# Output-norm statistics on ScalarE, with the first and last chunk reordered, in a selective-scan kernel

### What is the reference?

```python
proj = x @ x_proj_w.T + x_proj_b                  # 64 + 16 + 16 columns
dt_r, Bm, C = split(proj)
dt = softplus(dt_r @ dt_proj_w.T + dt_proj_b)
dA = exp(dt * -exp(A_log));  dBX = (dt * x) * Bm  # [b, l, 256, 16]
# inclusive scan over l: s[l] = dA[l] * s[l-1] + dBX[l]
y = sum_n s[..., n] * C[..., n]
x = layernorm(x + y)
x = layernorm(x + x @ (ternary(weight) * alpha).T + bias)
```

### Which lines change?

Three things are done at once.

- The second norm's statistics leave VectorE (`bn_stats` on PSUM). ScalarE copies each of the pair's tiles from PSUM to `xs` with a running sum, scales the two sums to the negated mean, and squares the copies about that mean with a running sum. This stands in slots 12 and 15, ahead of the slot's decays; the normalising pass then reads `xs`. VectorE keeps the `shift` products. TensorE may overwrite the bank once the copies are made.
- First chunk: `b_diag` is built after all of `prep` rather than half of it in between; the first half of stream 0's decays is made between `prep` steps; the loads of the second half of u are issued earlier.
- Last chunk: unit 3's product is made on VectorE, and the two norms run in three groups of tiles (2, 1, 1) with `bn_stats`, `bn_aggr` and a subtract-and-multiply pass on VectorE; each group has its own PSUM bank, buffer and store. The old slots of two further chunks are gone.

```diff
-STATS = {5: (0, 0), 9: (0, 1), 12: (1, 0), 15: (1, 1)}
+STATS = {5: (0, 0), 9: (0, 1)}
+END = (slice(0, QT), slice(QT, QT + 1), slice(QT + 1, LT))
...
 # SyncE, first chunk
+            first_u_load(1, 0)
             c_load(first, 0, 1, None)
-            for part in range(PARTS):
-                first_u_load(1, part)
+            first_u_load(1, 1)
+            first_u_load(1, 2)
...
 # ScalarE
             def rstd_of(c, k, q):
...
+                    act.wait_ge(S["squares_ok"], c.times(LT, (q + 1) * QT))
+                    spread = squares[:, ts]
...
+            def out_stats(c, q):
+
+                ts = slice(q * QT, (q + 1) * QT)
+                act.wait_ge(S["ffn_ps"], c.times(LT, (q + 1) * QT))
+                act.wait_ge(S["v_ok"], preps(c) * 2)
+                if c.off:
+                    act.wait_ge(S["shift_ok"], c.times(4, q - 1))
+                for t in range(QT):
+                    tt = q * QT + t
+                    nc.scalar.activation(xs[c.par][:, tt, :], misc[q][:, t * D:(t + 1) * D], ACT.Identity,
+                                         accum_out=sums[:, tt:tt + 1]).then_inc(S["copied"], 1)
+                act.wait_ge(S["copied"], c.times(LT, (q + 1) * QT))
+                nc.scalar.activation(neg_mean[:, ts], sums[:, ts], ACT.Copy, scale=-1.0 / D).then_inc(S["mean_ok"], 1)
+                act.wait_ge(S["mean_ok"], c.times(2, q + 1))
+                for t in range(QT):
+                    tt = q * QT + t
+                    nc.scalar.activation(w_t[:, t, :], xs[c.par][:, tt, :], ACT.Square, bias=neg_mean[:, tt:tt + 1],
+                                         accum_out=squares[:, tt:tt + 1]).then_inc(S["squares_ok"], 1)
...
             def post(c, s, place):
...
+                if (s, place) == (12, 0):
+                    out_stats(c, 0)
+                    rstd_of(c, 1, 0)
                 if (s, place) == (12, 1):
                     xn_transposed(c, 1)
-                    rstd_of(c, 1, 0)
                 if (s, place) == (13, 1):
                     normalise_out(c, 0)
-                if (s, place) == (15, 1):
+                if (s, place) == (15, 0):
+                    out_stats(c, 1)
                     rstd_of(c, 1, 1)
...
+            between = {7: range(0, 2), 9: range(2, 5), 10: range(5, G)}
             for s in range(1, UPC):
                 for place in range(2):
                     prep(first, s, place)
+                if s == 7:
+                    act.wait_ge(S["aneg_ok"], 1)
+                    act.wait_ge(S["zero_ok"], 2)
+                if s in between:
+                    first_decays(slice(0, NLS // 2), between[s])
...
 # VectorE
-                nc.vector.scalar_tensor_tensor(shift[:, ts], stats[:, q, MEAN], -1.0, rstd[:, ts],
-                                               ALU.mult, ALU.mult).then_inc(S["shift_ok"], 1)
...
+                    nc.vector.tensor_tensor(shift[:, ts], neg_mean[:, ts], rstd[:, ts], ALU.mult).then_inc(S["shift_ok"], 1)
...
             for s in range(UPC):
                 for place in range(2):
                     prep(first, s, place)
-                if s == 5:
-                    first_diagonal(range(0, BL // 2))
-            first_diagonal(range(BL // 2, BL))
+            first_diagonal()
...
+            scan(end, 1)
+            shift_of(tail + -1, 1, 1)
+            add_past(end, 3)
+            scan(end, 3)
...
+            nc.vector.tensor_tensor(h[:], h[:], c_all[:, g // H, ls], ALU.mult).then_inc(S["end_prod"], 1)
+            end_stats_of(0, 0)
+            end_stats_of(0, 1)
+            end_norm(0, 0)
...
 # TensorE: project (and b_transposed in the same way)
-                        pe.wait_ge(S["out_ok"], c.times(LT, -3 * LT + QT))
+                        pe.wait_ge(S["copied"], c.times(LT, -3 * LT + QT))
...
+            end_transposed(0)
+            end_transposed(1)
+            end_ffn(0, 0)
+            end_transposed(2)
+            end_ffn(0, 1)
+            end_ffn(1, 0)
+            end_ffn(2, 0)
```

More of the change, by code:

```diff
@@ L182, in selective_scan_ternary_kernel @@
         shift = sb("shift", [P, LT])
+        sums = sb("sums", [P, LT])
+        squares = sb("squares", [P, LT])
+        neg_mean = sb("neg_mean", [P, LT])
+        end_stats = sb("end_stats", [P, 6, 6])
+        end_moments = sb("end_moments", [P, 6, 2])
+        end_rstd = sb("end_rstd", [P, 6, 2])
         dbx = [pb(f"dbx{k}", [P, G // GB, GB, LS]) for k in range(2)]
@@ L193, in selective_scan_ternary_kernel @@
             decay_ok decay0_ok scan_ok past_ok first_ok carry_ok dbx_ok prod_ok y_ok y_sum0 y_sum1
-            stats_ok lnv_ok rstd_ok shift_ok xn_ok xnt_ok out_ok""".split()
+            stats_ok lnv_ok rstd_ok shift_ok xn_ok xnt_ok out_ok copied mean_ok squares_ok
+            end_prod end_bn end_st end_ln end_rs end_xn end_tr end_xnt end_ffn end_out""".split()
         S = {n: sem(n) for n in names}
@@ L200, in selective_scan_ternary_kernel, with end_tiles, end_scalars @@
         u_out, u_in = [sem("u_out0"), sem("u_out1")], [sem("u_in0"), sem("u_in1")]
+        end, tail = Chunk(NCH), Chunk(NCH - 1)
+        spare = dbx[ring(end, 1, 2)][:, 0].rearrange("p g l -> p (g l)")
+        end_bank = [misc[0], misc[1], spare]
+        end_xnt_buf = [e_t[:, :, :].rearrange("p t d -> p (t d)").rearrange("p (h l) -> p h l", h=H),
+                       w_t[:, 0, :].rearrange("p (h l) -> p h l", h=H), w_t[:, 1, :].rearrange("p (h l) -> p h l", h=H)]
+        def end_tiles(g):
+            return range(END[g].start, END[g].stop)
+        def end_scalars(k, g, t):
+            m = 3 * k + g
+            mean = end_stats[:, m, 1 + 3 * t:2 + 3 * t] if g == 0 else end_moments[:, m, 0:1]
+            return mean, end_rstd[:, m, t:t + 1]
         block = ctx.enter_context(nc.Block())
@@ L352, in _ @@
             sp.wait_ge(S["zero1_ok"], 1)
-            for i in range(NCH + 2):
+            for i in range(NCH):
                 for s in range(UPC):
                     slot(Chunk(i), s)
-            sp.wait_ge(S["stored"], 16 * 2 * NCH)
+            store(tail + -1, 1)
+            for g, done in ((0, 2), (1, 3), (2, 4)):
+                sp.wait_ge(S["end_out"], done)
+                sp.dma_start(out[rows(tail, len(end_tiles(g)) * P, END[g].start * P), :].rearrange("(t p) d -> p t d", p=P),
+                             xs[tail.par][:, END[g], :]).then_inc(S["stored"], 16)
+            sp.wait_ge(S["stored"], 16 * (2 * NCH + 1))
             sp.wait_ge(S["c_out"], 16 * NCH)
@@ L431, in _, with first_decays @@
                 prep(first, s)
-            for i in range(NCH + 1):
-                for s in range(UPC if i < NCH else 4):
+            for i in range(NCH):
+                for s in range(UPC):
                     slot(Chunk(i), s)
+            slot(end, 1)
         @block.scalar
         def _(act):
-            def first_decays(steps):
-                for n in range(G):
+            def first_decays(steps, channels):
+                for n in channels:
                     nc.scalar.activation(decay[0][:, steps, n, 1:LS],
@@ L581, in rstd_of @@
                 m, ts = 2 * k + q, slice(q * QT, (q + 1) * QT)
-                act.wait_ge(S["stats_ok"], c.times(4, m + 1))
+                if k == 0:
+                    act.wait_ge(S["stats_ok"], c.times(2, m + 1))
+                    spread = stats[:, q, SQUARES]
+                else:
+                    act.wait_ge(S["squares_ok"], c.times(LT, (q + 1) * QT))
+                    spread = squares[:, ts]
                 if c.off or k:
                     act.wait_ge(S["shift_ok"], c.times(4, m - 1))
-                nc.scalar.activation(rstd[:, ts], stats[:, q, SQUARES], ACT.Ln, bias=eps_col[:], scale=1.0 / D).then_inc(S["lnv_ok"], 1)
+                nc.scalar.activation(rstd[:, ts], spread, ACT.Ln, bias=eps_col[:], scale=1.0 / D).then_inc(S["lnv_ok"], 1)
                 act.wait_ge(S["lnv_ok"], c.times(4, m + 1))
                 nc.scalar.activation(rstd[:, ts], rstd[:, ts], ACT.Exp, scale=-0.5).then_inc(S["rstd_ok"], 1)
+            def out_stats(c, q):
[15 more added lines that the diff above has]
+                                         accum_out=squares[:, tt:tt + 1]).then_inc(S["squares_ok"], 1)
             def normalise(c, q):
@@ L598, in normalise_out @@
                     tt = q * QT + t
-                    nc.scalar.activation(xs[c.par][:, tt, :], misc[q][:, t * D:(t + 1) * D], ACT.Identity,
+                    nc.scalar.activation(xs[c.par][:, tt, :], xs[c.par][:, tt, :], ACT.Identity,
                                          bias=shift[:, tt:tt + 1], scale=rstd[:, tt:tt + 1]).then_inc(S["out_ok"], 1)
@@ L679, in _, with end_root, end_xnt @@
                     prep(first, s, place)
-            act.wait_ge(S["aneg_ok"], 1)
-            act.wait_ge(S["zero_ok"], 2)
+                if s == 7:
[3 more added lines that the diff above has]
+                    first_decays(slice(0, NLS // 2), between[s])
             act.wait_ge(S["dtt_ok"], 2)
```

(133 more changed lines are left out.)

### Where does the old version spend its time?

One profiled execution on the slowest core, in us unless ns is written; L12 is line 12 of the kernel. 1 busy time (PEld: TensorE's weight loads), 2 busy tenths in 40 slices (PEclk: granted clock), 3 DMA queues, 4 the chain that ended last, 5 costly groups with the idle time before them and its releaser, 6 DMA issues.

```text
span 805.4 us, 19510 instructions
## 1 busy us (share of the span) xinstructions
PE 694.2 (86%) x7206; PEld 609.3 (76%) x7206; DVE 734.7 (91%) x790; ACT 595.4 (74%) x1181; POOL 683.7 (85%) x574
## 2 busy tenths in 40 slices
PE   5488889798998979798897979899897989989885
PEld 3277788687887868787787868788786887878773
DVE  5569999999999999999999999999999999999981
ACT  4676688778788777878887777877877787787523
POOL 2159999898989989898989989899998999999980
PEclk9979999999999999999999999999999999999996
DMA  4868586684958667494956758596674858666100
GB/s 109 175 199 213 153 186 201 156 233 99 233 160 211 181 164 223 117 244 126 220 176 153 219 134 216 156 218 188 158 217 126 210 164 207 189 157 198 32 27 27
DMA packets 190019, 136.47 MB, mean 169 GB/s; under 512 B 84898, under 2 KB 169700, under 8 KB 189924
## 3 DMA queue, kind: packets, MB, share of 16 engines
q1 hardware_dynamic: 188962, 134.42, 62.8%
q10 hardware_dynamic: 962, 0.80, 0.3%
HBM read 111.59 MB, written 23.59 MB: 168 GB/s over the span
## 4 chain that ended last, share of the span: by engine, by line
POOL 74%; issue 21%; PE 2%; POOLq 1%; ACT 1%; DMA 1%; DVE 0%; SPq 0%; ACTq 0%; DVEq 0%
POOL states L423 65%; POOL past L391 7%; POOL a_first L406 2%; POOL carry L396 1%; PE misc L1044 1%; DMA w_proj<-in_xproj_t 1%; PE misc L1086 0%; POOLq L390 0%; POOLq L134 0%; PE misc L1030 0%; PE y L932 0%; PE misc L970 0%; POOLq L422 0%; ACT e_t L607 0%; PE misc L1042 0%
## 5 line engine op out<-in xcount | busy, mean ns | idle before, releaser
L423 POOL TENSOR_TENSOR states<-states,c_all 128x1024 f32<-128x1024 f32 x256 | 605.5, 2367 | 20.9 <-DVE states L724 2.1
L724 DVE TENSOR_TENSOR_SCAN states<-decay,dbx 128x1024 f32<-128x1024 f32 x256 | 583.4, 2280 | 21.3 <-ACT decay L455 8.9
L455 ACT ACTIVATE decay<-dtt,a_neg 128x508 f32<-128x508 f32 x504 | 327.4, 711 | 0.0
L904 PE MATMUL dbx<-b_diag,u_stack 128*128 128x64 bf16 x4096 | 273.5, 246 | 18.4 <-DVE states L724 15.4
L932 PE MATMUL y<-ident,states 128*128 128x128 f32 x2048 | 271.7, 276 | 9.5 <-POOL states L423 5.9
L904 PEld LDWEIGHTS dbx<-b_diag,u_stack 128*128 128x128 bf16 x4096 | 247.9, 122 | 36.9 <-DVE states L724 22.2
L932 PEld LDWEIGHTS y<-ident,states 128*128 128x128 f32 x2048 | 236.2, 143 | 37.1 <-POOL states L423 14.3
L391 POOL TENSOR_TENSOR past<-a_first,states 128x8 f32<-128x8 f32 x192 | 53.7, 279 | 55.6 <-DVE states L724 54.5
L1044 PE MATMUL misc<-w_ffn,e_t 128*128 128x256 f32 x256 | 74.3, 413 | 0.0
L496 ACT ACTIVATE u_parts<-misc 128x512 bf16<-128x512 f32 x32 | 19.1, 596 | 55.8 <-PE misc L979 55.8
L585 ACT ACTIVATE rstd<-stats,eps_col 128x2 f32<-128x2 f32 x64 | 18.7, 292 | 56.3 <-DVE stats L788 56.3
(11 more groups left out here) (75 smaller groups left out, 546.2 us busy)
## 6 DMA issues: line engine op xcount, KB each, us to landing
c_all<-c_scr SPq DMA_DIRECT2D x128, 512.0 KB, 4.9
u_stack<-u_scr SPq DMA_DIRECT2D x256, 128.0 KB, 3.7
u_scr<-u_parts SPq DMA_DIRECT2D x30, 384.0 KB, 4.4
out_y<-xs SPq DMA_DIRECT2D x32, 256.0 KB, 3.3
xt<-in_x_t SPq DMA_DIRECT2D x14, 512.0 KB, 5.1
b_diag<-b_scr SPq DMA_DIRECT2D x240, 8.0 KB
b_scr<-b_parts SPq DMA_DIRECT2D x16, 128.0 KB, 2.0
u_scr<-u_parts SPq DMA_DIRECT2D x6, 128.0 KB, 1.9
```

The source lines that it names most:

```text
L423: nc.gpsimd.tensor_tensor(h[:], h[:], c_all[:, g // H, ls], ALU.mult).then_inc(S["prod_ok"], 1)
L455: nc.scalar.activation(decay[g][:, :, j, 1:LS], dtt[c.par][:, h, :].rearrange("p (s l) -> p s l", l=LS)[:, :, 1:LS], ACT.Exp, scale=a_neg[ ...
L724: nc.vector.tensor_tensor_scan(out=states[r][:].rearrange("p g l -> p (g l)"), data0=decay[g][:, ls].rearrange("p g l -> p (g l)"), data1= ...
L904: last = nc.tensor.matmul(dbx[r][:, b, :, k * BL:(k + 1) * BL].rearrange("p g l -> p l g"), u_stack[c.par][:, blk, h * P:(h + 1) * P], b_d ...
```

### How long did it take before?

| | before |
|---|---|
| median of 3 runs | 809.34 us (808.71 to 809.92) |
| profiled execution | 807.23 us, span 805.4 us |
| VectorE busy | 734.7 us (91%) |
| PE busy | 694.2 us (86%) |
| GpSimd busy | 683.7 us (85%) |
| ScalarE busy | 595.4 us (74%) |
| 100 to 700 us: VectorE, GpSimd, ScalarE busy | 577.25, 546.62, 475.18 us of 600 |

### Did it help?

The edit cost 2.0% of the run time.

| | before | after |
|---|---|---|
| median | 809.63 us (4 runs) | 825.6 us (825.12 to 826.72, 4 runs) |
| ratio | | 1.0199 (95%: 1.0182 to 1.0217) |
| span of the profiled execution | 805.4 us | 823.4 us |
| 100 to 700 us: VectorE, GpSimd, ScalarE busy | 577.25, 546.62, 475.18 us | 544.53, 522.20, 505.73 us |

What follows compares the result with a forecast made beforehand. VectorE was taken as the fuller engine, but in-order ScalarE would delay the next scan behind the statistics: 809.3 + 35 (14 boundaries at 2.5) - 15 (ends) = 829 us, range 802 to 846; slower 0.75.

Steps and rivals of the forecast that it cites:

- The main cause: ScalarE, in order: statistics ahead of decays the next scan needs and of slot 12's transposed copy; scan 3 to 5 us later.
- The loss per chunk: Chunk boundaries: scan 3 to 5 us later, about 1 us won back elsewhere; 2.5 us over 14 boundaries, +35 us.
- Its chain from the ffn's end to the scan: Slot 15 on ScalarE: copies, squares, accumulator reads, negated mean, logarithm, exponential and decays, about 4.9 us, scan at 411 us.
- the accumulator reads: ScalarE, second pair's statistics: four accumulator reads put at 0.75 us in the chain before the scan.
- The fuller engine: Steady state: VectorE, busy 577 of 600 us, is fuller than GpSimd; if its load alone counted, up to 19 us back.
- the prediction's way to the other side: Statistics fit ScalarE's idle time, scan not delayed, GpSimd bounds the chunk at some 45.7 us: 785 us; faster 0.22.
- The ends: First and last chunk: savings at head and end, together -15 us.
- At the head: First chunk: VectorE no longer builds half the diagonal before the second half of u; saves about 4 us.
- At the end: Last chunk: product and norms on VectorE, last group of one tile; saves about 9 us there, 2 us before it.

### Why the total came out right, and which steps did not

**The main cause, which the prediction named.** ScalarE runs its list in order, and the new statistics stand in it ahead of two things that others wait for: the decays of slot 15, which the next chunk's first scan needs, and the transposed copy of slot 12, which the ffn and the fill behind it on TensorE need. The chunk's period grew from 46.65 to 48.63 us, 28.1 us over 14 chunks of the trace. By slots, the scan-to-scan time rose by 1.54 us in slot 15 (the wait for decays, up to 2.7 us), by 0.76 us in slot 14 and by 0.26 us in slot 13 (the late fill), and fell by 0.48 us in slot 12 where VectorE's statistics had stood. With the second pair's statistics put behind the decays, nothing else removed, VectorE's waits for decays fell from 34.5 to 8.8 us in 600 us and the kernel took 815.69 us. With both pairs behind, it took 808.32 us, against 799.7 us with the first and last chunk changed and the statistics left on VectorE. The order is therefore the larger part of the loss, by mean periods 1.17 of 1.98 us a chunk, by medians (48.60, 46.98 and 46.63 us) 1.62. The remaining 0.8 us goes with the statistics on ScalarE even in the later places: VectorE's wait for an exponential in slot 2, which takes 0.33 us longer, and, in some chunks, a shift blocked behind GpSimd. The two places can't be priced one by one: with the first pair alone put behind, the kernel took 839.74 us, as the time won in slots 13 and 14 went largely into a longer wait for the decays (slot 15 took 5.37 us), and some chunks met the blocked shift or a TensorE clock of 1.2 GHz.

**The loss per chunk was over-sized.** The prediction had 2.5 us a chunk, 35 us; it was 2.0 us, 28 us. It had the scan 3 to 5 us later and about 1 us won back elsewhere; by the slots, 2.6 us were lost in slots 13 to 15 and 0.6 us won back in slots 12 and 2. Its chain from the ffn's end to the scan was 4.9 us long (its terms add up to 4.75); one chunk of the changed kernel's trace has 4.06 us (417.63 to 421.69). The term that was off is the accumulator reads, 0.75 us for four: they overlap the next pass. Two copies with their reads took 0.87 us from the first start to the negated mean (417.67 to 418.54), where copies alone were put at 1.0 us, and two squares with theirs 1.12 us (418.78 to 419.90).

**"The fuller engine" was the wrong reading.** The prediction began with VectorE as the fuller engine, busy 577 of 600 us, and priced its relief at up to 19 us if its load were all that counts. A chunk has two halves with different limits. The busy times of the kernel before in slots 2 to 9 and in slots 10 to 1 of one chunk (window, length, busy by engine, granted clock, DMA):

```profile
413.61:439.07 25.46, 20.86 (x242) 19.08 (x241) 24.41 (x26) 20.49 (x41) 22.01 (x20) 1.00 0.57 150
439.07:460.19 21.12, 21.12 (x215) 18.28 (x213) 20.30 (x22) 16.19 (x33) 20.08 (x15) 1.00 0.82 212
```

The columns are PE, PEld, DVE, ACT, POOL. GpSimd works 22.01 of 25.46 us in the first half and 20.08 of 21.12 us in the second, and half of the 1.04 us left there is gaps between its instructions. What GpSimd waits for VectorE, in the first half and then in the second, by the view of waits:

```profile
POOL past L391 <- DVE states L724: 2.3, 2, 1.3
POOL states L423 <- DVE states L724: 0.4, 1, 0.4
POOL carry L396 <- DVE states L724: 0.2, 1, 0.2
...
POOL past L391 <- DVE states L724: 0.5, 1, 0.5
```

2.9 us in slots 2 to 9, 0.5 us in slots 10 to 1: in the second half, where both output statistics stood, GpSimd was nearly never waiting for VectorE. With these two passes cut from 693 to 176 ns (8 of 256 columns) and nothing given to ScalarE, the median period stayed at 46.63 us, and GpSimd then ran through that half without a wait: eight products with what stands between them filled 21.10 us. So there was next to nothing to win from moving them, and the prediction's way to the other side (785 us, if ScalarE's idle time held the work) had no ground: even with both pairs placed behind, the kernel came to 808.32 us. TensorE's records also fill that half (21.12 of 21.12 us); its ends are modelled, and what would bind there with a faster GpSimd was not tried.

The Trainium skill's page "Perfetto Trace Analysis", section "Identifying the Most-Contended Engine", has one optimize the engine with the highest occupancy first; the kernel with the shortened passes speaks against it here, as 1.0 us a chunk less on the engine that was busy 96% of the time won nothing. Its section "Optimization Strategy" adds that the most-contended engine can change from one regime to the next, and the waits of GpSimd (2.9 and 0.5 us in the two windows) agree with that. The busy times of the windows don't show the change: in slots 10 to 1 VectorE, with 20.30 us, is still fuller than GpSimd, with 20.08 us.

**The ends gave 10.1 us, not 15.** At the head 4 us were forecast, since VectorE would no longer wait for the diagonal; it did go on 4.3 us earlier (20.57 rather than 24.88 us), but the first scan came 1.5 us earlier (33.34 rather than 34.84 us) and that of slot 2 in the second chunk 1.0 us. In the five other kernels with the same head that second scan started between 84.78 and 86.59 us (85.92 before the change), so a single trace doesn't settle this 1.0 us. The first fill waits for the loads of u_stack, and the queue that issues them is in order and takes 3.90 us for six of them (23.34 to 27.24), so the last two went out at 27.93 rather than 29.34 us. At the end 2 + 9 us were forecast and 2.1 + 7.0 measured. A part of the 7.0 is TensorE's clock. Busy times of the last 15.4 us of the span, first of the changed kernel, then of the kernel with the first and last chunk changed and the statistics on VectorE, in which the last scan is followed by 20.2 us (799.4 less 779.21), not 17.1:

```profile
808.00:823.40 15.40, 9.73 (x44) 6.71 (x44) 8.68 (x20) 4.69 (x18) 0.43 (x1) 0.88 0.15 52
```

```profile
784.00:799.40 15.40, 10.86 (x32) 6.34 (x30) 5.71 (x15) 3.91 (x14) 0.00 (x0) 0.61 0.10 34
```

The granted clock is a mean of 0.88 against 0.61 of the full speed of 2.4 GHz (half is 1.2 GHz); the first two groups of four ffn matmuls take 1.06 us each on the chain in the one and 2.00 us each in the other. In both the clock fell behind TensorE's longest wait for a product of that stretch (1.89 and 2.22 us).

**The sum.** 809.3 + 28.1 - 10.1 gives 827.3 from the parts of the traces, and 825.6 was measured; the traced execution of the kernel before was a short one (807.23 us). The prediction said 809.3 + 35 - 15 = 829. Two terms were too large by 7 and by 5 us, with opposite signs; that the total came out nearer than its steps is luck.

### What carries over to other kernels?

Before moving work off the fullest engine, cut the period into stages and ask in each whether anything waits for that engine; here VectorE was 96% busy, also in the half where GpSimd hardly ever waited for it, and 1.0 us a chunk less of it changed the median period by nothing. On an engine that runs in order, look first at what will stand behind the moved work: 2.7 us of statistics ahead of 1.3 us of decays turned idle ScalarE time into a 2.7 us wait of the scan. The remedy to try is the place in the list, and its worth ends where the next limit begins.

### What did the hardware show that was not expected?

A VectorE instruction on two elements a partition, both operands in SBUF, took from 0.13 to 2.35 us: where it started inside a product of GpSimd it ended with it (408.67 to 410.99 beside a product that ended at 410.98; 412.38 to 414.62 beside one that ended at 414.60). In the seven traces no shift that started outside a product took over 0.163 us, and all 112 that took over 0.17 us started inside one and ended within 0.03 us of a product's end. The scan behind it came that much later, and the kernel with the shortened statistics ran into it in every fourth chunk. The Trainium skill's page "SBUF — State Buffer", section "Who interferes with whom", states that a VectorE instruction with two SBUF inputs contends with a GpSimd instruction that reads SBUF, over a port pair that is an exclusive lock, and that the order of issue decides who blocks; by that rule a two-element shift waits for the rest of the product, and these traces agree. The scan, which reads dbx from PSUM beside the decays, kept its 2.28 us next to the products in every kernel here.

TensorE's granted clock also fell in the middle of a kernel: with the first pair's statistics alone put behind the decays, it was 0.50 to 0.63 over slot 2 of four chunks, and that slot took 4.6 to 5.6 us rather than 2.96. In three of the four TensorE had been busy only 7% of slot 0, where it waited for that slot's late scan; in the fourth it had been busy 73% of it, as in the chunks whose clock stayed at 1.00, so these traces give no single cause.
